# Layer 0 attention: a group's four heads in four column strips, values and ones multiplied apart

**Profiler page.** The page is one execution under the profiler, slowest core; times in us unless marked ns, Lnnn a source line. Parts: engine busy times, 40 slices in busy tenths (PEclk is TensorE's granted clock), DMA queues, the critical chain, the costliest instruction groups (busy, mean ns, idle before and its releaser), DMA issues.

```text
span 3575.1 us, 44023 instructions
## 1 busy us (share of the span) xinstructions
PE 3481.3 (97%) x17312; PEld 2719.4 (76%) x17312; DVE 1827.2 (51%) x2492; ACT 1565.1 (44%) x2231; POOL 802.0 (22%) x424
## 2 busy tenths in 40 slices
PE   7999999999999999999989999999999999999998
PEld 6655678788888888887776556787888888888876
DVE  5767333355355455454457763234554554544544
ACT  3344522455455455454323445224554554544542
POOL 4100343201201201201441004432012022022023
PEclk9999999999999999999999999999999999999999
DMA  5211233312212212101252113343121121121012
GB/s 162 64 38 42 96 121 134 115 33 60 68 27 68 60 27 69 59 22 33 79 172 59 40 37 104 116 150 101 27 68 60 27 74 54 27 74 54 21 39 77
DMA packets 223070, 246.52 MB, mean 69 GB/s; under 512 B 48624, under 2 KB 157168, under 8 KB 222832
## 3 DMA queue, kind: packets, MB, share of 16 engines
q1 hardware_dynamic: 222864, 243.71, 22.7%
HBM read 197.77 MB, written 33.29 MB: 65 GB/s over the span
## 4 chain that ended last, share of the span: by engine, by line
PE 88%; DVE 6%; ACT 2%; DMA 2%; POOL 1%; issue 1%; SPq 1%; DVEq 0%; ACTq 0%
PE ps L728 22%; PE ps L730 21%; PE ps L729 21%; PE ps L858 9%; PE ps L886 7%; PE ps L817 5%; PE ps L869 2%; DVE half L1584 2%; ACT e L1271 1%; DMA graw<-in_w_kv_dram 1%; DVE nmax L1728 1%; POOL gl L1347 1%; PE ps L792 1%; DVE act L1504 1%; POOL cl L1347 0%
## 5 line engine op out<-in xcount | busy, mean ns | idle before, releaser
L1124 ACT ACTIVATE ph<-ps 128x512 fp32r<-128x512 f32 x768 | 459.2, 598 | 759.4 <-PE ps L858 759.3
L1483 DVE TENSOR_TENSOR pl<-ps,ph 128x512 fp32r<-128x512 f32 x768 | 511.5, 685 | 324.6 <-ACT ph L1124 323.2
L1728 DVE TENSOR_REDUCE nmax<-ps 128x1 f32<-128x1536 f32 x256 | 449.9, 1758 | 389.1 <-PE ps L730 388.8
L1347 POOL TENSOR_TENSOR gl<-graw,gh 128x1024 fp32r<-128x1024 f32 (+1 forms) x204 | 422.0, 2069 | 763.7 <-ACT gh L1124 763.5
L1124 ACT ACTIVATE gh<-graw 128x1024 fp32r<-128x1024 f32 (+1 forms) x204 | 188.4, 923 | 678.4 <-PE ps L730 654.1
L1347 POOL TENSOR_TENSOR qwl<-qraw,qwh 128x1024 fp32r<-128x1024 f32 x64 | 154.3, 2411 | 1427.7 <-ACT qwh L1124 1427.7
L858 PE MATMUL ps<-ident,e 128*128 128x128 f32 x3072 | 457.9, 272 | 0.9 <-ACT e L1271 0.9
L858 PEld LDWEIGHTS ps<-ident,e 128*128 128x128 f32 x3072 | 380.8, 140 | 101.8 <-issue 1.8
L1271 ACT ACTIVATE e<-ps,nmax 128x1536 f32<-128x1536 f32 x256 | 394.2, 1540 | 115.2 <-DVE nmax L1728 115.2
L1584 DVE TENSOR_REDUCE half<-ps 128x1 f32<-128x512 f32 x512 | 350.8, 690 | 159.1 <-PE ps L817 153.1
L1195 ACT ACTIVATE ex<-ps 128x1024 f32<-128x1024 f32 x256 | 259.6, 1024 | 262.4 <-PE ps L869 262.4
(11 more groups left out here) (176 smaller groups left out, 5573.6 us busy)
## 6 DMA issues: line engine op xcount, KB each, us to landing
graw<-in_wo_dram SPq DMA_DIRECT2D x80, 512.0 KB, 3.5
qraw<-in_wq_dram SPq DMA_DIRECT2D x64, 512.0 KB, 4.9
craw<-in_ctxT_dram SPq DMA_DIRECT2D x32, 512.0 KB, 3.6
rb<-inv1s SPq DMA_DIRECT2D x64, 256.0 KB, 4.0
graw<-in_w_kv_dram SPq DMA_DIRECT2D x48, 256.0 KB, 2.6
graw<-in_wq_dram SPq DMA_DIRECT2D x16, 512.0 KB, 4.6
qp<-qh SPq DMA_DIRECT2D x128, 64.0 KB, 2.0
graw<-in_wbase_dram SPq DMA_DIRECT2D x16, 512.0 KB, 3.5
```

What stands on the lines that cost most here:

```text
L1124: return sc.activation(o, i, ACT.Copy, scale=scale)
L1347: return po.tensor_tensor(o, i, h.bitcast(F32), ALU.subtract)
L1483: return v.tensor_tensor(o, i, h.bitcast(F32), ALU.subtract)
L1728: v.tensor_reduce(nmax[:, j % 2, t:t + 1], ps[:, s_bank(j, t):s_bank(j, t) + 3, :].rearrange("p a n -> p (a n)"), X, ALU.max, negate=True) ...
```

**Old kernel.**

- time, median of 3: 3579.4 us (3578.32 to 3580.08)
- profiled execution: 3576.93 us, span 3575.1 us
- granted clock, mean: 0.993
- PE busy: 3481.3 us, 97%
- DVE busy: 1827.2 us, 51%
- ACT busy: 1565.1 us, 44%
- POOL busy: 802.0 us, 22%
- L886, exps times values: 247.3 us in 1792 records
- L817, max scores: 250.0 us in 512
- L869, scores: 163.4 us in 512

**Reference program.**

```python
q = einsum('bqd,hd->bqh', layernorm(x), wq)      # 32 heads of 32
k, v = ctx @ wk.T, ctx @ wv.T                    # 8 heads of 32, each repeated 4 times
scores = einsum('bhqd,bhkd->bhqk', q, k) / sqrt(32)
out = einsum('bhqk,bhkd->bhqd', softmax(scores), v)
x = x + einsum('bqh,dh->bqd', out, wo)
```

**Change tried.** A group's tiles are now taken by pair of chunks first and by head second. After every second tile comes a round: for one chunk of 128 keys, four products of the values (32 columns) with the exps of the four heads, each in its own strip of 32 partitions of one bank, and then four products of a 128 x 32 block of ones with the same exps, into the strips of another bank. So the group's outputs stand in one bank and its sums, already spread over the partitions, in another. ScalarE copies the outputs once a group, VectorE takes the reciprocal of the whole sum bank (128 x 512), and GpSimd multiplies. The way of the sums through DRAM, the low copies and the additions are gone. The scores' banks turn by chunk (three banks) instead of by tile (four), the exp is taken by chunk, and the max-score items use three banks in turn from item 44 on instead of two. The query operand has three slots instead of two.

```diff
-        OB0 = (6, 7)
-        st_bank = lambda u: 2 + 2 * (u % 2)
+        OB0, RB0 = 6, 7
+        st_bank = lambda c: 3 + c % 3
...
-            return SB0 + (g * NI0 + k) % 2
+            n = g * NI0 + k
+            return SB0 + n % 2 if n < NE0 else SB0 + (n - NE0) % 3      # NE0 = 44
...
 def scores0(g, j, u):
-                    pe.wait_ge(exp0_done, n + GT + 1)
                     for i in range(2):
-                        c = 2 * u + i
-                        mm = pe.matmul(ps[:, st_bank(u) + i, :], kp[0:NK0 + 2, g % 3, c * P:(c + 1) * P],
-                                       qp[0:NK0 + 2, g % 2, j, :], start=True, stop=True)
-                    mm.then_inc(st_ready, 1)
+                        c, n = 2 * u + i, chunk0(b, g, j, u, i)
+                        pe.wait_ge(exp0_done, n + 1)
+                        pe.matmul(ps[:, st_bank(n - 2 * b * NT0), :], kp[0:NK0 + 2, g % 3, c * P:(c + 1) * P],
+                                  qp[0:NK0 + 2, g % 3, j, :], start=True, stop=True).then_inc(st_ready, 1)
...
-                def pv0(g, j, u):
-                    if u == 0:
-                        pe.wait_ge(o0_free, head0(b, g, j) + (H0 + 1))
-                    parts = 1 if u == 0 else 2
-                    for h in range(parts):
-                        q = slice(h * T // parts, (h + 1) * T // parts)
-                        for i in range(2):
-                            o = ps[i * VR:i * VR + VO, OB0[j % 2], q]
-                            mm = pe.matmul(o, vx[:, g % 2, 2 * u + i, 0:VO], ex[:, (g * GT + j * UT + u) % RX0, i * T:(i + 1) * T][:, q],
-                                           start=u == 0, stop=u == UT - 1, skip_group_check=True)
+                def strip(j):
+                    return slice(j * HD0, (j + 1) * HD0)
+
+                def pv0(g, u, i):
+                    first, last = u == 0 and i == 0, u == UT - 1 and i == 1
+                    if first:
+                        if b * KV0 + g > 0:
+                            pe.wait_ge(o0_free, b * KV0 + g)
+                            pe.wait_ge(inv0_done, b * KV0 + g)
+                    pe.wait_ge(exp0_done, chunk0(b, g, R0 - 1, u, i) + 4)
+                    for j in range(R0):
+                        e = ex[:, (tile0(b, g, j, u) - b * NT0) % RX0, i * T:(i + 1) * T]
+                        mm = pe.matmul(ps[strip(j), OB0, :], vx[:, g % 2, 2 * u + i, :], e, start=first, stop=last, skip_group_check=True)
+                    for j in range(R0):
+                        e = ex[:, (tile0(b, g, j, u) - b * NT0) % RX0, i * T:(i + 1) * T]
+                        mm = pe.matmul(ps[strip(j), RB0, :], ones0[:, :], e, start=first, stop=last, skip_group_check=True)
                     mm.then_inc(pv0_done, 1)
...
 for g in range(KV0):                      # TensorE
                     for i in range(GT):
-                        first, second, third = ahead0(g, i) if g + 1 < KV0 else ([], [], [])
-                        stream0(first)
-                        scores0(g, i // UT, i % UT)
-                        stream0(second)
-                        pending.append((g, i // UT, i % UT))
-                        if i % 2 == 1 and len(pending) > LAG0:
-                            for n in range(2):
-                                pv0(*pending.pop(0))
-                        stream0(third)
+                        u, j = divmod(i, R0)
+                        scores0(g, j, u)
+                        if g + 1 < KV0:
+                            stream0(ahead0(g, i))
+                        if j % 2 == 1 and (g > 0 or u > 0):
+                            pv0(*((g, u - 1) if u > 0 else (g - 1, UT - 1)), j // 2)
...
-                    sc.activation(ex[:, i % RX0, :], s, ACT.Exp).then_inc(exp0_done, 1)
+                    for i in range(2):
+                        c = chunk0(b, g, j, u, i)
+                        sc.wait_ge(st_ready, c + 1)
+                        sc.activation(ex[:, n % RX0, i * T:(i + 1) * T], ps[:, st_bank(c - 2 * b * NT0), :], ACT.Exp).then_inc(exp0_done, 1)
...
-                def low_out0(g, j):
-                    sc.copy(low0[0:VR + VO, j % 2, :], ps[0:VR + VO, OB0[j % 2], :]).then_inc(low0_out, 1)
+                def out0(g):                                                # at i == 4 of group g + 1
+                    sc.wait_ge(pv0_done, round0(b, g, UT - 1, 1) + 1)
+                    sc.copy(act[:, g, :], ps[:, OB0, :]).then_inc(o0_free, 1)
...
-                def fold0(g, j):
-                    v.tensor_tensor(act[j * HD0:(j + 1) * HD0, g, :], ps[0:HD0, OB0[j % 2], :], low0[VR:VR + HD0, j % 2, :],
-                                    ALU.add).then_inc(o0_free, 1)
...
 def invert0(g):                           # VectorE; at i == 4 of group g + 1, before at i == 10
-                    v.wait_ge(sum0_landed, b * (KV0 * 16) + (g + 1) * 16)
-                    v.tensor_reduce(all0[:, :], sum0[:, :, :].rearrange("p r n -> p n r"), X, ALU.add).then_inc(sum0_added, 1)
-                    v.reciprocal(inv0[:, :], all0[:, :]).then_inc(inv0_done, 1)
+                    v.wait_ge(pv0_done, round0(b, g, UT - 1, 1) + 1)
+                    if g > 0:
+                        v.wait_ge(act0_done, b * KV0 + g)
+                    v.reciprocal(rb0[:, :], ps[:, RB0, :]).then_inc(inv0_done, 1)
```

More of the change, by code:

```diff
@@ L54 @@
 NT0 = KV0 * GT
-VR, VO = 2 * HD0, HD0 + 1
 NK0 = 3 * HD0
@@ L81 @@
 KVL = 8 * 16
-LAG0, LAG1 = 4, 2
+LAG1 = 2
 RX0 = 8
 NI0 = 2 * GT
+NE0 = 44
 NDV = 33
@@ L100, in block_program @@
         k1s = nc.dram_tensor("k1s", [B, 2, KV1, P, S1], F32).ap()
-        sum0s = nc.dram_tensor("sum0s", [B, KV0, 2, R0 * T], F32).ap()
         max0s = nc.dram_tensor("max0s", [B, KV0, 2 * R0, T], F32).ap()
-        inv0s = nc.dram_tensor("inv0s", [B, KV0, R0 * T], F32).ap()
         inv1s = nc.dram_tensor("inv1s", [B * H1, T], F32).ap()
@@ L146, in block_program @@
         nmp = sb("nmp", [P, 2 * R0, TT], F32R)
-        sum0 = sb("sum0", [P, 2, R0 * T // P], F32)
-        all0 = sb("all0", [P, R0 * T // P], F32)
-        inv0 = sb("inv0", [P, R0 * T // P], F32)
         rb0 = sb("rb0", [P, T], F32)
-        low0 = qraw[:, :, :].rearrange("p (s a) n -> p s (a n)", s=2)
+        ones0 = sb("ones0", [P, HD0], F32)
         t4 = sb("t4", [P, 4, TT], F32)
@@ L168, in block_program @@
                 kp = sb("kp", [P, 3, S], F32R, inner)
-                qp = sb("qp", [P, 2, R0, T], F32R, inner)
+                qp = sb("qp", [P, 3, R0, T], F32R, inner)
                 qh = sb("qh", [P, KV0, T], F32R, inner)
                 ql = sb("ql", [P, KV0, T], F32R, inner)
-                vx = sb("vx", [P, 2, C0, VO + 1], F32, inner)
+                vx = sb("vx", [P, 2, C0, HD0], F32, inner)
         with ExitStack() as part:
@@ L251, in block_program @@
         vx_ready = sem("vx_ready")
+        ones0_laid = sem("ones0_laid")
         ones_laid = sem("ones_laid")
@@ L261, in block_program @@
         pv0_done = sem("pv0_done")
-        low0_out = sem("low0_out")
         o0_free = sem("o0_free")
-        sum0_stored = [sem(f"sum0_stored{i}") for i in range(2)]
-        sum0_landed = sem("sum0_landed")
-        sum0_added = sem("sum0_added")
         inv0_done = sem("inv0_done")
-        inv0_stored = sem("inv0_stored")
-        rb0_landed = sem("rb0_landed")
         act0_done = sem("act0_done")
@@ L310, in tile0, with chunk0, round0 @@
         def tile0(b, g, j, u):
-            return b * NT0 + (g * GT + j * UT + u)
-        def head0(b, g, j):
-            return b * H0 + (g * R0 + j)
+            return b * NT0 + (g * GT + u * R0 + j)
+        def chunk0(b, g, j, u, i):
+            return 2 * tile0(b, g, j, u) + i
+        def round0(b, g, u, i):
+            return b * (KV0 * C0) + g * C0 + 2 * u + i
         def item0(b, g, k):
@@ L322, in item_bank @@
         def item_bank(g, k):
-            return SB0 + (g * NI0 + k) % 2
+            n = g * NI0 + k
+            return SB0 + n % 2 if n < NE0 else SB0 + (n - NE0) % 3
         def ahead0(g, i):
[L328 to L335, removed]
+            places = [2 * i + 12, 2 * i + 13]
+            return [(g + 1 + k // NI0, k % NI0) for k in places if g + 1 + k // NI0 < KV0]
         def early0(n):
@@ L343, in early0 @@
             return [(1, n - 2 * GT - 4)] if n > 2 * GT + 4 else []
-        def sum0_count(b, g, j):
-            return b * (H0 * 16) + (g * R0 + j) // 2 * 32 + 64
         def head1(b, h, j):
@@ L410, in _ @@
             sp.sem_inc(out_stored, 16)
-            for i in range(2):
-                sp.sem_inc(sum0_stored[i], 32)
             for b in range(B):
@@ L496, in pack_q @@
                     for r in range(3):
-                        sp.dma_start(qp[r * HD0:(r + 1) * HD0, g % 2, j, :].bitcast(F32),
+                        sp.dma_start(qp[r * HD0:(r + 1) * HD0, g % 3, j, :].bitcast(F32),
                                      (qh, ql)[r % 2][j * HD0:(j + 1) * HD0, g, :].bitcast(F32)).then_inc(q_packed[g % 2][j], 16)
@@ L504, in pack_max @@
```

(128 more changed lines are left out.)

**Forecast.** TensorE was taken as the limit in layer 0's attention. From 3579.4 us, 26 off for steady blocks, 48 added for reciprocal stalls and 4 for exps and strip skew gave 3605 us, range 3562 to 3645.

**Outcome.** The edit cost 1.1% of the run time.

The changed kernel takes 3620.2 us (median of four, 3615.4 to 3624.2) against 3579.2 us: 1.0114 times as long, 95% interval 1.0096 to 1.0132. It is slower by 41 us. Two of its four runs took 3615.4 and 3616.7 us, at a mean granted clock of 0.988; the other two took 3623.7 and 3624.2 us, at 0.985 and 0.984. The profile is of the run of 3616.7 us.

A forecast was written before the change was run, and what follows sets the result against it.

The forecast's parts named there:

- The round costs what it did: Layer 0's attention: eight products of 512 columns, four strips at once, cost the same 1.85 us a round; arithmetic gains nothing.
- The reciprocal and its stall: Reciprocal of 512 elements takes about 3.7 us; the round reopening the sum bank waits, 24 us a batch, 48 in all.
- The gain in the steady blocks: Max scores on three banks, first item later: 0.25 us less in each of about 53 blocks a batch, 26 us off.
- The exps by half tiles: In layer 0's attention, exps by half tiles and the skew of four strips together add a guessed 4 us.
- The way to the other side: Reciprocal of 512 costs no more than a reduction, 0.70 us; stall about 8 us, kernel about 3567; faster by over 0.2%: 0.17.
- the near-side miss: Only two strips ever active: a round takes 1.7 us more, 128 times, kernel about 3820 us; chance one in six.

**Why the prediction was right, and what it missed.**

The main cause of the 41 us is the reciprocal. The sums of a group now stand in a full bank, so VectorE inverts 512 elements a partition in 3.35 us where it inverted 16 in 0.25, and the round that opens this bank for the next group waits for it. With 16 elements inverted and the rest of the change in place the kernel took 3553.2 us: 67 us less, and 25 us less than before the change. A smaller part of the 67 us, 22.6 us in the profiled execution, is not the stall itself but half clock behind it. Step by step:

- **The round costs what it did.** It was forecast that eight products of 512 columns in four strips take 1.85 us, if four strips run at once. They do: 1.85 us from the start of a round to the scores behind it, and a full clock throughout the attention once the stalls were taken away. The Trainium skill, "TensorE: Matmul & The Clock Gate", section "Part 3: Packing small matmuls — row/col tiling", states that small matmuls placed on different 32 x 32 tiles of the array, each with its own slice of the output, run concurrently. The trace agrees: eight fp32 products of 512 columns took 1.85 us in four strips, where eight of 256 columns took that in two.
- **The reciprocal and its stall.** An estimate of 3.7 us from 169 ns for four elements and 253 ns for sixteen; it took 3.35. Twelve stalls of 3.6 us and two of 2.6 were forecast, 48 us; the blocks grew by 3.52 and 2.19 us, 46.6 us. The Trainium skill, "VectorE: DVE Perf Modes", section "First, the fixed hardware budget", says that the reciprocal is an iterative divide with a repeat count of 8. The traces agree that an element is dear, but show no count of repeats: 256 elements took 1.75 us and 512 took 3.35, 6.3 ns an element and 4.9 times the 0.68 us of a reduction of 512.
- **The gain in the steady blocks** was sized at 0.25 us a block, 26 us. The mechanism, a third bank for the max scores, was right, but the size was off: the blocks fell from 4.52 to 4.16 us, 35 us over 100 blocks, and before, one block in eight was 5.92 us behind one of 3.46, which the even spread of items took away, 4 us more. The whole fall by difference is 46.9 us; the other 8 are the start of each batch and about 5 us that the kernel before lost at a lower clock of its own. With two banks put back the block took 4.76 us and the kernel 3678.7 us.
- **The exps by half tiles** were put at 4 us by a guess and cost 12.3: in the last group of a batch, which has no max scores between its products, the fourth chunk of scores waits for the exp of the first, since three banks turn in place of four, and 22 blocks take 3.53 us in place of 2.97. That three banks are the reason is read from this wait and from the kernel; no run put the fourth bank back.
- **The missed step** was the clock. The sum took a stall of 3.6 us as 3.6 us. Behind each of the twelve stalls of 3.44 us TensorE ran at half clock for a while (0.50 in the stretch right behind one) and the next block took 1.4 to 2.6 us longer, 22.6 us in all. It went with the stalls: with 16 elements inverted the attention ran at a clock of 1.00.

So the total of 3605 us was 15 us short: 31 us too little for half clock and exps, against a fall forecast 21 us too small and stalls forecast 1 us too long, besides about 5 us outside the attention that the runs do not explain and 1 us between the profiled execution and the medians. That it came as near as 15 us is in part luck, as the two large misses went opposite ways. The way to the other side, a reciprocal as cheap as a reduction, did not come about; its own terms (3579.4 - 26 + 8 + 4) add up to 3565 us and not to the 3567 stated. Nor did the near-side miss, only two strips active at a time.

Where VectorE's time goes matters less than who waits for it. When ScalarE copied the sum bank and VectorE inverted the copy, with all of the 3.35 us kept, the kernel took 3581.6 us, level with the kernel before within 0.2%. What then remained in each group was 0.6 us for the second copy and a stall of 1.0 us, where the max scores waited for a bank that VectorE, busy with the reciprocal, had not read; and in five of twelve groups a block at a lower clock behind it.

**What to carry to other kernels.**

A layout that leaves a result spread over the partitions saves copies and transfers, but the elementwise work on it grows by the same factor: 16 elements a partition became 512, and the price has to be read for the operation itself, since a reciprocal took five times as long as a reduction of the same size. If a bank has to be read before TensorE opens it again, let a fast copy free it and do the slow operation on the copy: here that took the kernel from 3620.2 to 3581.6 us, level with the kernel before and no faster. And price a stall of a saturated TensorE with what follows it, here another 1.4 to 2.6 us behind each stall of 3.44 us.

**What the runs showed of the hardware.**

- A stall of 3.44 us was followed by half clock in twelve of twelve cases, and one of 2.84 us in twelve of twelve (the max scores on two banks). One of 1.84 us was in seven of twelve, with the same work around it. Where it came behind the stalls of 1.84 and 3.44 us, it cost 1.4 to 1.7 us in most cases and 2.4 to 2.6 behind four of the long ones; it did not grow in proportion to the stall.
- A stall of 2.12 us in the last group of a batch was followed by full clock in both batches with the max scores on three banks, and by a clock of 0.67 in both with two banks. The length of the stall alone does not decide.
- Behind a wait of 1.02 us, with another of 0.53 us shortly ahead of it, five of twelve groups still had a block of 5.57 to 5.85 us in place of 4.16.
- The kernel before had a block of 5.63 us in place of 4.51, at a mean clock of 0.80, with no idle time of TensorE over 0.19 us in the 40 us ahead of it. What lowered the clock there is open.
- Four column strips with fp32 operands worked at the rate a strip had with two: eight products of 128 x 32 by 512 columns took 1.85 us in four strips, eight of 128 x 33 by 256 columns 1.85 us in two.
